# A mixture-of-experts and attention pipeline: a scatter in three gaps, late weights spread, and unread products behind each step

## The chip, the cores and the metric

One core of one Trainium2 chip. The metric is the device time of one execution in microseconds; where several runs are given it is their median. The kernel is written in Bass: every engine has its own instruction stream, and streams meet in semaphores alone. PE is TensorE, DVE VectorE, ACT ScalarE, POOL GpSimd; SP issues only DMAs, and ACT and POOL can issue DMAs too.

## What is computed

```python
h = _L0_tok_ref(x, ...)                   # layernorm, conv 1, 2, 3 with relu, layernorm, a 128 to 64 product
h = jnp.concatenate([h, txt], axis=1)     # 128 + 77 tokens for each of 128 batch elements, 64 wide
h = h + _L0_attn_ref(_layernorm(h), ...)  # gated linear attention with a running maximum (a scan over tokens)
h = h + _L0_ffn_ref(_layernorm(h), ...)   # 16 experts, top 2

def _L0_ffn_ref(x, gate_w, gate_b, w1, b1, w2, b2, gamma, beta):
    topk_vals, topk_idx = jax.lax.top_k(x @ gate_w + gate_b, K)
    topk_w = jax.nn.softmax(topk_vals, axis=-1)
    h = jax.nn.relu(jnp.einsum('bsh,ehf->bsef', x, w1) + b1)
    expert_out = jnp.einsum('bsef,efh->bseh', h, w2) + b2
    sel = jnp.take_along_axis(expert_out, topk_idx[:, :, :, None], axis=2)
    y = x + jnp.sum(topk_w[..., None] * sel, axis=2)
    return layernorm(y) * gamma + beta
```

## The kernel before

The batch is cut into 16 groups of 8 elements, and the work is a pipeline of 22 turns. In turn t the core computes conv 1 and 2 of group t, conv 3 of group t-1, the attention's first half of group t-2 and its second half of group t-3; in between it runs the experts of groups older than that. There is a convolution in turns 0 to 15 (and conv 3 in turn 16); from turn 16 on the pipeline drains. A turn has 12 places (0 to 11) at which PE may run an expert step.

One group is one segment of tokens. Its way through the experts: load_segment reads the gate's logits (L571 on), choose, take_offsets and assign on DVE find for every token its two experts and a row in a list sorted by expert (slot, L937), with counts that PE sums (count, L1590). POOL scatters the token rows to that list in DRAM (scatter, L1449): 13 columns of 128 tokens, 2 indirect DMAs for each, 26 in all. The list is read back as 11 x tiles of a segment (slots; 176 for the kernel). A step (expert_steps, L1596) is three things of three neighbouring slots: the hidden product (L1608, its relu on ACT L1255), the turning of an x tile (L1613, copied by ACT L1251), and the result product (L1619, copied by ACT L1260, bias added by DVE L953). The result is stored, and POOL gathers the rows back (gather, L1466), again 26 indirect DMAs. Then close_first on DVE (L955, the end of it L972) combines and finds the variance, close_root on ACT (L1095 on) takes its root, close_last finishes.

The convolutions read activations as two halves of 16 bits: ACT writes the high half (high, L1113) and POOL subtracts it from the full value for the low half (low, L1396). low(k, i) is the low half of the input to the convolution k+1 of group i (k = 3: the input to the last product, `res`). PE's conv waits for it, at L1510.

Expert weights are loaded per slot by load_experts (L552) as 4 pieces; for slots of the drain two of the four are issued on ACT (L560 and L561), behind whatever ACT does at that place. Late slots have 12 weight buffers rather than 4, some lying over tiles that are free by then (act, full, x_room, w_hi, w_lo).

The order of everything is made at build time. plan() (L47) walks turns and places and decides which step runs where, which gather and scatter goes into which of four gaps of POOL's program, where chunks close, and where weights are loaded. POOL's program for a turn is: low(2, t-1), gap A, low(1, t), gap B, low(0, t+1), gap C, low(3, t-1), gap D. Before the change gap A of a steady turn holds one gather and gap B one whole scatter. SEQ (L435 on) is the order in which PE's uses of three PSUM tiles called `double` follow each other; PE's loop over turns begins at L1621, DVE's at about L1000, ACT's at about L1290, SP's at about L625. The tiles conv_bank (two) serve only the convolutions.

## Time and profile before

| | us |
|---|---|
| median of 3 runs | 2164.64 (2164.54 to 2166.36) |
| the profiled execution | 2160.37 |
| its span on the core | 2158.5 |
| PE busy | 1735.2 (80%) |
| DVE busy | 1419.9 (66%) |
| ACT busy | 1219.3 (56%) |
| POOL busy | 1124.5 (52%) |
| DMA engines, mean over the span | 109 GB/s |

All rows further down come from the profiled execution, which is one run. A span is cut into 40 slices of 54 us in the page; a row of the waits tells how long an engine stood before a line and whose end ended it; a row of the timeline is one instruction, or several alike in a row (x3), with the idle time before it in brackets and what released it. "issue" means that the profile shows nothing that was waited for. DMA-issuing instructions are not counted as busy, save POOL's indirect ones.

### The profile page before, as it was taken

The numbers are of one execution on the slowest core, as the hardware profiler recorded it, in microseconds if no ns is written. First come the engines' busy times: TensorE is split into PE (matmuls) and PEld (weight loads), VectorE is DVE, ScalarE is ACT, GpSimd is POOL, SyncE is SP. The second block draws the span as 40 slices with busy tenths as digits, with TensorE's granted clock in tenths as the row PEclk, the third lists the DMA queues.
The fourth block names the chain that finished last, engine by engine and source line by source line (L and its number), as shares of the span: only waits on it lengthen the run. The fifth ranks groups of instructions, "written<-read, shape, count | busy, mean of one in ns | idle before, by whom it ended". The sixth has DMA issues, their size and how long they took to land. (4 is left out here: it accounts for less than half of the span.)

```text
span 2158.5 us, 33167 instructions
## 1 busy us (share of the span) xinstructions
PE 1735.2 (80%) x9872; PEld 1010.0 (47%) x9872; DVE 1419.9 (66%) x3080; ACT 1219.3 (56%) x2741; POOL 1124.5 (52%) x1036
## 2 busy tenths in 40 slices
PE   4688999698989898998989898989898846766440
PEld 1234444355555555454545454545455534545430
DVE  3345676657686968787878787777777672644124
ACT  2346576566666758485857575766666634533220
POOL 3111111616575757575756565656565767074755
PEclk9899999899999999898999999989998866755555
DMA  4000010234444444453535354444444646354621
GB/s 162 15 18 18 1 46 20 79 96 115 127 125 113 140 121 131 113 139 98 154 95 158 99 146 110 132 116 136 110 133 119 167 114 188 102 168 129 174 74 47
DMA packets 308435, 234.59 MB, mean 109 GB/s; under 512 B 98272, under 2 KB 290656, under 8 KB 308128
## 3 DMA queue, kind: packets, MB, share of 16 engines
q1 hardware_dynamic: 259528, 191.34, 31.2%
q0 software_dynamic: 26624, 26.93, 5.2%
q10 hardware_dynamic: 22104, 14.21, 2.4%
q8 instruction: 79, 1.29, 0.3%
q14 instruction: 100, 0.82, 0.1%
HBM read 169.67 MB, written 62.66 MB: 108 GB/s over the span
## 5 line engine op out<-in xcount | busy, mean ns | idle before, releaser
L1510 PE MATMUL conv_bank<-act,w_hi 128*128 128x512 f16 x2400 | 757.2, 398 | 138.5 <-POOL act L1396 121.8
L1449 POOL DMA_INDIRECT xs_dram<-rows,slot x416 | 495.9, 1192 | 210.3 <-issue 127.0
L1396 POOL TENSOR_TENSOR act<-full,act 128x512 f16<-128x512 f32 x128 | 152.2, 1215 | 623.8 <-ACT act L1113 623.5
L1510 PE MATMUL conv_bank<-act,w_lo 128*128 128x512 f16 x1200 | 475.0, 396 | 0.0
L1466 POOL DMA_INDIRECT got<-es_dram,slot x390 | 400.0, 1026 | 133.6 <-issue 116.5
L1510 PEld LDWEIGHTS conv_bank<-act,w_hi 128*128 128x128 f16 x2400 | 238.2, 102 | 451.7 <-issue 111.0
L1510 PEld LDWEIGHTS conv_bank<-act,w_lo 128*128 128x128 f16 x1200 | 121.1, 101 | 158.7 <-issue 23.9
L1126 ACT ACTIVATE x_room<-conv_bank,cb 128x512 f32<-128x512 f32 x48 | 32.9, 686 | 247.9 <-PE conv_bank L1510 247.9
L1255 ACT ACTIVATE hid<-double,expert 128x128 f32<-128x128 f32 x584 | 165.8, 375 | 0.0
L1251 ACT ACTIVATE xT<-double 128x256 f32<-128x256 f32 x176 | 66.4, 377 | 175.6 <-PE double L1619 144.3
L953 DVE TENSOR_TENSOR o_tile<-o_tile,expert 128x256 f32<-128x256 f32 x146 | 108.8, 745 | 81.3 <-ACT o_tile L1260 73.0
L1619 PE MATMUL double<-expert,hid 128*128 128x64 f32 x1168 | 162.2, 286 | 0.0
L1619 PEld LDWEIGHTS double<-expert,hid 128*128 128x128 f32 x1168 | 155.3, 207 | 2.9
L1608 PE MATMUL double<-xT,expert 64*128 64x128 f32 x1168 | 111.6, 312 | 49.9 <-issue 29.6
L1106 ACT ACTIVATE h<-h,shift,rstd 128x128 f32<-128x128 f32 x256 | 101.9, 485 | 71.9 <-DVE shift L760 71.9
L1608 PEld LDWEIGHTS double<-xT,expert 64*128 64x128 f32 x1168 | 82.9, 199 | 112.5 <-issue 75.9
L1106 ACT ACTIVATE x_room<-x_room,shift,rstd 128x192 f32<-128x192 f32 x256 | 128.7, 598 | 6.6 <-DVE shift L760 6.6
L1092 ACT ACTIVATE lnv<-var,eps 128x8 f32<-128x8 f32 x64 | 20.1, 315 | 179.4 <-DVE var L754 179.3
L748 DVE BATCH_NORM_STATS2 stats<-x_room 128x6 f32<-128x192 f32 x256 | 77.2, 375 | 61.2 <-ACT x_room L1126 51.8
L1613 PE MATMUL double<-ident,x_tile 128*128 128x128 f32 x352 | 85.4, 328 | 31.2 <-DMA x_tile<-xs_dram 31.2
L765 DVE TENSOR_TENSOR full<-x_room,gam 128x1536 f32<-128x1536 f32 x32 | 64.2, 2007 | 66.0 <-ACT x_room L1106 66.0
L766 DVE TENSOR_TENSOR full<-full,bet 128x1536 f32<-128x1536 f32 (+1 forms) x64 | 95.5, 1493 | 2.2
(260 smaller groups left out, 3211.3 us busy)
## 6 DMA issues: line engine op xcount, KB each, us to landing
expert<-in_experts SPq DMA_DIRECT2D x560, 128.5 KB
x_tile<-xs_dram SPq DMA_DIRECT2D x176, 128.0 KB
es_dram<-o_tile SPq DMA_DIRECT2D x176, 128.0 KB
x_room<-in_x SPq DMA_DIRECT2D x16, 768.0 KB, 4.5
stream<-tok_dram SPq DMA_DIRECT2D x16, 768.0 KB
tok_dram<-tm SPq DMA_DIRECT2D x13, 576.0 KB
xs_dram<-rows,slot POOLq DMA_INDIRECT x416
got<-es_dram,slot POOLq DMA_INDIRECT x390
```

The lines of the kernel that those rows point to most:

```text
L748: last = dve.bn_stats(stats[k][:, b, :], source(k, b))
L766: dve.tensor_tensor(full_of(k), full_of(k), gains(k, bet), ALU.add).then_inc(norm_ready[k], 1)
L953: dve.tensor_tensor(o[:, :, :], o[:, :, :], experts[WHICH[q]][:, :, 192:256], ALU.add).then_inc(expert_result_ready, 1)
L1106: last = act.activation(source(k, b), source(k, b), ACT.Identity, bias=shift[:, k, b:b + 1], scale=rstd[k][:, b:b + 1])
L1255: last = act.activation(hid[hidden % 2][:, n, :], tile[:, n % 2, 128 * (n // 2):128 * (n // 2) + 128], ACT.Relu, bias=experts[WHICH[hidden ...
L1396: last = pool.tensor_tensor(halves(k, 1)[:, w], full_of(k)[:, w], halves(k, 0)[:, w], ALU.subtract)
L1449: pool.indirect_dma_start(xs_dram[s.no % XR], bass.IndirectOffsetOnAxis(ap=slot[0:p, s.no % GR, m, col:col + 1], axis=0), rows[0:p, rows_a ...
L1466: pool.indirect_dma_start(got[BUFFER[c]][0:p, col - first, m, :], None, es_dram[s.no % ER][0:s.slots * QR], bass.IndirectOffsetOnAxis(ap=s ...
L1510: mm = pe.matmul(dst, wt[k][:, o:o + T], src[:, half, w_in, :, kh:kh + J], start=(n == 0), stop=(n == last_n))
L1608: mm = pe.matmul(tile[:, n % 2, at_:at_ + 128], wt[q, n, 0:128], xT[q, at_:at_ + 128], start=True, stop=True)
L1613: mm = pe.transpose(tile[:, 1, 256 + 128 * n:384 + 128 * n], x_tiles[turned_ % XRING][:, 2 * n:2 * n + 2, :].rearrange("p n f -> p (n f)") ...
L1619: mm = pe.matmul(tile[:, 0, 256 + 64 * n:320 + 64 * n], hid[result % 2][:, n, :], experts[WHICH[result]][:, n, 128:192], start=True, stop= ...
```

## The change

In plan() the scatter of turns before 16 gets room for 4, 18, 4 and 0 DMAs in gaps A, B, C and D, where it had none in A and 26 in B; it may begin in gap A of the turn in which its segment is routed for t below 16. The gather still goes first in gap A. From turn 16 on the order in a gap depends on the turn as before, but gathers may be let in earlier by closes that end earlier: for turns 16 and 17 a close at the turn's second point (close_first on DVE, close_root on ACT) now stands in the middle of the turn and not at its end. With the planner followed, turn 17 gets gather 11 in gap A, gather 12 in gap C and scatter 14 in gap D (before: gather 11, none, scatter 14), and turn 18 only scatter 15 (before gather 12 and scatter 15).

Late weights are loaded at 2 slots' worth in every 3 places, two and one in turn, and behind the other DMAs of their place: turn 17 starts with 2, 1, 2, 1 where it had 6, 1, 1, 2.

For segments routed in the middle of a turn, the counts are multiplied before the first two score products rather than after step 10, take_offsets stands right behind the choice, and ACT issues load_segment behind the eviction at place 8.

PE gets keep_busy(n): n products of 128x128 by 128x512 in 16 bits, written to conv_bank0, which nobody reads any more. From turn 17 on three of them stand behind each step (46 steps, 138 products), and 64 more ahead of the step that turns the first x tile of the last segment.

```diff
--- before.py
+++ after.py
@@ -84,18 +84,20 @@
                 c, pos = chunk_close, int(point[1])
                 if c < len(chunks) and c in gathered_at and gathered_at[c] < (t, pos) and (pos or t > NG + 3):
                     closes[t, pos] = c
-                    closed_at[c] = (t, 2 * pos if t < NG else 1 if pos == 0 else 4)
+                    closed_at[c] = (t, 2 * pos if t < NG + 2 else 1 if pos == 0 else 4)
                     finishes[(t, pos) if t > NG + 3 else (t + 1, 0)] = c
                     chunk_close += 1
             else:
                 gap = "ABCD".index(point)
-                room = (26, 26, 0, 0)[gap] if t < NG else 26
+                room = 26
+                scatter_room = (4, 18, 4, 0)[gap] if t < NG else 26
                 work = moves.setdefault((t, gap), [])
 
                 def scatter():
-                    nonlocal room, seg_scatter
+                    nonlocal room, scatter_room, seg_scatter
+                    room = min(room, scatter_room) if t >= NG else scatter_room
                     while room > 1 and seg_scatter < len(segs) and ((segs[seg_scatter].routed - 1, 3) if segs[seg_scatter].routed > NG
-                                                                    else (segs[seg_scatter].routed, 1)) <= (t, gap):
+                                                                    else (segs[seg_scatter].routed, int(t >= NG))) <= (t, gap):
                         s = segs[seg_scatter]
                         lo = s.width - scatter_left[s.no]
                         n = min(room // 2, s.width - lo)
@@ -126,11 +128,13 @@
                         if gather_left[c] == 0:
                             gathered_at[c] = (t, gap)
                             chunk_gather += 1
-                if gap == 1 or t >= NG + 3:
+                if t >= NG and (gap == 1 or t >= NG + 3):
                     scatter()
                     gather()
+                elif t >= NG or gap == 0:
+                    gather()
+                    scatter()
                 else:
-                    gather()
                     scatter()
         t += 1
     step_of = {x: k for k, (_, x, _) in enumerate(steps) if x is not None}
@@ -149,9 +153,9 @@
         if q < late_slot:
             weight = after(step_of.get(q - 1), opened - 2)
         else:
-            weight = after(None, max(LATE * PLACES, routed * PLACES, step_place[step_of[q]] - 6))
+            weight = (max(LATE * PLACES + (q - late_slot) * 2 // 3, routed * PLACES + (q - seg_of_slot[q].slot0) // 2, step_place[step_of[q]] - 6), 1 << 20)
             if before[q] is not None:
-                weight = max(weight, (out_place[before[q]] + 1, -1))
+                weight = max(weight, (out_place[before[q]] + 1, 1 << 20))
             if weight[0] >= (NG + 1) * PLACES:
                 act_weights.setdefault(weight[0], []).append(q)
         moved.setdefault(load[0], []).append((load[1], 0, q))
@@ -448,8 +452,8 @@
                ("f", 2, act_step_done, 0, 0), ("i", 2, act_step_done, 0, 0), ("k", 2, keys_ready, 1, 1),
                ("m7",), ("c31", 1, relu_done[3], 2, 2),
                ("tm0", 3, token_rows_copied, 2, 1), ("tm1", 3, token_rows_copied, 2, 2), ("lg", 3, logits_ready, 1, 1), ("m8",),
-               ("v", 2, values_ready, 1, 1), ("q", 2, queries_ready, 1, 1), ("o", 2, act_step_done, 0, 0), ("c20", 0, relu_done[2], 2, 1), ("m9",),
-               ("sc0", 2, masked_scores_ready, 4, 1), ("sc1", 2, masked_scores_ready, 4, 2), ("m10",), ("ct_last",),
+               ("v", 2, values_ready, 1, 1), ("q", 2, queries_ready, 1, 1), ("o", 2, act_step_done, 0, 0), ("c20", 0, relu_done[2], 2, 1), ("m9",), ("ct_last",),
+               ("sc0", 2, masked_scores_ready, 4, 1), ("sc1", 2, masked_scores_ready, 4, 2), ("m10",),
                ("sc2", 2, masked_scores_ready, 4, 3), ("sc3", 2, masked_scores_ready, 4, 4),
                ("c21", 0, relu_done[2], 2, 2), ("den", 2, act_step_done, 0, 0), ("m11",), ("vt", 2, turned_values_copied, 1, 1))
         PLACE, FREED, READ_AT, free_when = {}, {}, {}, {}
@@ -1032,7 +1036,7 @@
                 if on(t - 3):
                     normed2(t - 3)
                 bias_results(t, 6)
-                if (t, 1) in CLOSE and on(t):
+                if (t, 1) in CLOSE and t < NG + 2:
                     close_first(CLOSE[t, 1])
                 if on(t - 2):
                     gates(t - 2)
@@ -1050,6 +1054,8 @@
                     choose(s)
                 if on(t + 1):
                     norm_gains(0, t + 1, norm_lo_ready[2], t)
+                for s in routed_at(t, True):
+                    take_offsets(s)
                 if on(t - 2):
                     for n in range(2):
                         mask(t - 2, n)
@@ -1059,8 +1065,6 @@
                 if on(t - 2):
                     normalizer(t - 2)
                 bias_results(t, 10)
-                for s in routed_at(t, True):
-                    take_offsets(s)
                 if on(t - 2):
                     mask(t - 2, 2)
                     mask(t - 2, 3)
@@ -1073,7 +1077,7 @@
                 for s in routed_at(t, True):
                     assign(s)
                 bias_results(t, 11)
-                if (t, 1) in CLOSE and not on(t):
+                if (t, 1) in CLOSE and t >= NG + 2:
                     close_first(CLOSE[t, 1])
                 if (t, 1) in FINISH:
                     close_last(FINISH[t, 1])
@@ -1334,15 +1338,15 @@
                     relu(3, t - 1, 1)
                 if on(t - 3):
                     turned_copy(t - 3)
-                if (t, 1) in CLOSE and on(t):
+                if (t, 1) in CLOSE and t < NG + 2:
                     close_root(CLOSE[t, 1])
                 if on(t - 3) and t >= NG:
                     save(act, t - 3)
-                    for s in routed_at(t, True):
-                        load_segment(act, s)
                 if on(t + 1):
                     root(0, t + 1)
                 evict(t, 8)
+                for s in routed_at(t, True):
+                    load_segment(act, s)
                 if on(t + 1):
                     scale_rows(0, t + 1)
                 if on(t - 2):
@@ -1375,7 +1379,7 @@
                     values(t - 2)
                 if on(t - 1):
                     high(3, t - 1, result_turned, t - 1)
-                if (t, 1) in CLOSE and not on(t):
+                if (t, 1) in CLOSE and t >= NG + 2:
                     close_root(CLOSE[t, 1])
 
         @block.gpsimd
@@ -1593,10 +1597,17 @@
                 pe.matmul(tile[:, 0, 0:E], before[:, :], counts[:, :], start=True, stop=True)
                 pe.matmul(tile[:, 0, E:2 * E], all_ones[:, :], counts[:, :], start=True, stop=True).then_inc(offsets_made, 1)
 
+            def keep_busy(count):
+
+                for _ in range(count):
+                    pe.matmul(conv_bank[0][:, :], w_hi[1][:, 0:128], w_hi[1][:, 0:512], start=True, stop=True)
+
             def expert_steps(t, k):
 
                 for step in STEPS_AT.get(places(t, k), ()):
                     hidden, turned_, result = STEPS[step]
+                    if turned_ == SEGS[-1].slot0:
+                        keep_busy(64)
                     tile = take(pe, "step", step)
                     if hidden is not None:
                         wt = experts[WHICH[hidden]]
@@ -1619,8 +1630,12 @@
                             mm = pe.matmul(tile[:, 0, 256 + 64 * n:320 + 64 * n], hid[result % 2][:, n, :],
                                            experts[WHICH[result]][:, n, 128:192], start=True, stop=True)
                         mm.then_inc(expert_product_done, 1)
+                    if t > NG:
+                        keep_busy(3)
 
             for t in range(TURNS):
+                if t == NG + 1:
+                    pe.wait_ge(relu_done[3], 2 * NG)
                 if t == 2:
                     pe.wait_ge(patterns_made, PATTERNS)
                     pe.wait_ge(attn_constants_made, 1)
@@ -1686,12 +1701,12 @@
                 if on(t):
                     conv(2, t, 0)
                 expert_steps(t, 9)
+                for s in routed_at(t, True):
+                    count(s)
                 if on(t - 2):
                     for n in range(2):
                         scores(t - 2, n)
                 expert_steps(t, 10)
-                for s in routed_at(t, True):
-                    count(s)
                 if on(t - 2):
                     for n in range(2, 4):
                         scores(t - 2, n)
```

## Rows read from the trace of the kernel before

**Rows 1.** The page's slices of the span: TensorE's granted clock in tenths.

```profile
PEclk9899999899999999898999999989998866755555
```

**Rows 2.** Waits (engine line waited for: us in total, times, longest us).

```profile
POOL act L1396 <- ACT act L1113: 623.5, 37, 39.7
...
PE conv_bank L1510 <- POOL act L1396: 121.8, 15, 31.7
```

**Rows 3.** Windows: busy us of each engine, PEclk, DMA share, GB/s; turn 10 to 11.

```profile
1092.51:1205.41 112.90, 102.96 (x618) 58.98 (x618) 89.96 (x192) 75.25 (x171) 70.40 (x63) 0.95 0.46 126
```

**Rows 4.** Timeline of POOL around that turn (start us, us, what, idle before and releaser).

```profile
1117.04 1.00 POOL L1466 DMA_INDIRECT got<-es_dram,slot  x1 [0.15 <-issue]
...
1150.31 0.99 POOL L1466 DMA_INDIRECT got<-es_dram,slot  x1 [0.31 <-issue]
1158.25 4.18 POOL L1396 TENSOR_TENSOR act<-full,act 128x512 f16<-128x512 f32 x3 [6.96 <-ACT act L1113]
1162.60 1.81 POOL L1449 DMA_INDIRECT xs_dram<-rows,slot  x1 [0.17 <-issue]
...
1189.19 1.18 POOL L1449 DMA_INDIRECT xs_dram<-rows,slot  x1 [0.31 <-issue]
...
1202.17 3.18 POOL L1396 TENSOR_TENSOR act<-full,act 128x512 f16<-128x512 f32 x3
```

**Rows 5.** Timeline of PE: starts of turns 5, 6 and 11, and products behind it.

```profile
416.31 1.04 PE L1510 MATMUL conv_bank<-act,w_hi 128*128 128x512 f16 x2 [12.00 <-POOL act L1396]
...
525.72 1.04 PE L1510 MATMUL conv_bank<-act,w_hi 128*128 128x512 f16 x2 [6.49 <-POOL act L1396]
...
1205.41 1.04 PE L1510 MATMUL conv_bank<-act,w_hi 128*128 128x512 f16 x2 [7.04 <-POOL act L1396]
...
1206.66 1.06 PE L1510 MATMUL conv_bank<-act,w_hi 128*128 128x512 f16 x2
...
1210.12 0.60 PE L1510 MATMUL conv_bank<-act,w_hi 128*128 128x512 f16 x2
...
1210.77 0.59 PE L1510 MATMUL conv_bank<-act,w_hi 128*128 128x512 f16 x2
```

**Rows 6.** Timeline of ACT at the end of turn 10.

```profile
1195.30 3.19 ACT L1106 ACTIVATE h<-h,shift,rstd 128x128 f32<-128x128 f32 x8 [4.94 <-DVE shift L760]
...
1202.93 1.17 ACT L1113 ACTIVATE res<-full 128x512 f16<-128x512 f32 x2
```

**Rows 7.** Timeline of DVE at the end of turn 10.

```profile
1193.34 0.42 DVE L953 TENSOR_TENSOR o_tile<-o_tile,expert 128x256 f32<-128x256 f32 x1
...
1202.14 5.71 DVE L953 TENSOR_TENSOR o_tile<-o_tile,expert 128x256 f32<-128x256 f32 x1 [1.02 <-ACT o_tile L1260]
```

**Rows 8.** Windows, ten steps of the drain alone.

```profile
2025.00:2067.00 42.00, 32.18 (x168) 28.67 (x168) 4.45 (x10) 15.18 (x54) 22.48 (x24) 0.50 0.64 182
```

**Rows 9.** Timeline of POOL in the drain.

```profile
1890.07 1.01 POOL L1449 DMA_INDIRECT xs_dram<-rows,slot  x1 [57.85 <-DVE slot L937]
...
1986.19 1.01 POOL L1449 DMA_INDIRECT xs_dram<-rows,slot  x1 [25.18 <-DVE slot L937]
...
2071.12 0.95 POOL L1466 DMA_INDIRECT got<-es_dram,slot  x1 [16.64 <-DVE stream L964]
```

**Rows 10.** Timeline of PE in the drain.

```profile
1942.76 0.69 PE L1613 MATMUL double<-ident,x_tile 128*128 128x128 f32 x2 [3.30 <-DMA x_tile<-xs_dram]
...
2025.31 0.69 PE L1613 MATMUL double<-ident,x_tile 128*128 128x128 f32 x2 [14.35 <-DMA x_tile<-xs_dram]
...
2036.29 1.23 PE L1608 MATMUL double<-xT,expert 64*128 64x128 f32 x8 [0.60 <-issue]
...
2040.34 1.23 PE L1608 MATMUL double<-xT,expert 64*128 64x128 f32 x8 [0.60 <-issue]
```

**Rows 11.** Timeline of ACT in the drain.

```profile
1785.10 0.89 ACT L1202 ACTIVATE arena<-arena 128x820 f32<-128x820 f32 x1 [13.46 <-issue]
...
1899.58 0.31 ACT L1099 ACTIVATE y_rstd<-y_var,eps 128x13 f32<-128x13 f32 x1 [8.72 <-DVE y_var L972]
```

## The prediction

> **What bounds the kernel now.** I read the slices of the clock first, then the waits, then one steady turn as a window, then that turn's boundary engine by engine, then the end.
>
> The granted clock [rows 1] splits the span in two: 0.8 to 0.9 up to about 1950 us, then 0.5 to 0.6. So there is a steady part (turns 4 to 15, one group of the convolutions in each) and a drain (turns 16 to 21, no convolutions, experts alone).
>
> In a steady turn PE is busy 102.96 of 112.90 us, DVE 89.96, ACT 75.25, POOL 70.40 [rows 3]. So PE sets the pace with 9.9 us in which it is not. The waits name most of that: PE at L1510 behind POOL's subtraction L1396, 121.8 us in 15 waits [rows 2]. Nobody should be misled by the 623.5 us above it: that is POOL idle, which costs nothing.
>
> The boundary of turn 11 shows how the wait arises. POOL runs in order: a gather from 1117.04 whose last DMA is at 1150.31, 6.96 us idle, low(1) at 1158.25, all 26 scatter DMAs from 1162.60, and only then, at 1202.17, the low half for the next turn's first convolution [rows 4]. PE has nothing from about 1198.4 and starts at 1205.41 after 7.04 us of wait [rows 5]. And it then runs slowly: three products of 512 columns take 1.25 us (1205.41 to 1206.66) and later 0.65 us (1210.12 to 1210.77) [rows 5]. That is the 1.2 and the 2.4 GHz level; the slow stretch of 3.8 us costs about half of itself, some 2 us. Both together, 9.2 us, are the most that a boundary can give back.
>
> In the drain the steps run at the low clock, 4.05 us from one to the next (2036.29 to 2040.34), and PE stands at x tiles whose rows POOL has not scattered: 14.35 us at 2025.31, where the scatter began at 1986.19 behind a 25.18 us wait for its slots [rows 9, 10]. The tail is gathers of POOL from 2071.12 on [rows 9], and the combination behind them.
>
> **Part 1: the scatter in three parts, turns 4 to 15.** The 26 DMAs go 4 / 18 / 4: after the gather, after low(1), and after low(0). Nothing is added. The four in front need 4 x 1.26 = 5.1 us and meet 6.96 us of idle [rows 4], so low(1) keeps its time with 1.9 us to spare. Eighteen are then ahead of low(0): the nineteenth stood at 1189.19 [rows 4], so low(0) can start there instead of at 1202.17, 13 us sooner. The last four end near 1197.5, before the high half of the res step at 1202.93 [rows 6] that low(3) needs. So the 7.04 us wait goes, all of it.
>
> What is late next? DVE is the late one: ACT's scaling of conv 2's output stands 4.94 us for DVE's shift and starts at 1195.30, and its high half is done at 1204.1 [rows 6]. That chain reaches PE's turn_result some 9 us behind the new start of the convolution, so it doesn't hold PE at first, but ACT's and DVE's work after the boundary moves up only as far as they can. On top, low(0) now lies beside DVE's busiest stretch. DVE's L953, 0.42 us by itself at 1193.34, took 5.71 us under the two POOL subtractions at 1202.14 [rows 7]: a DVE addition beside a POOL subtraction may lose its whole length. Low(0) is 3.18 us alone and low(1), which has that company already, 4.18 us [rows 4]. I charge 2 us (bounds 0 and 4.2), and 2.2 us more because ACT and DVE regain only some 5 of the 9.2 us. **5 us per boundary**, bounds 0 and 9.2.
>
> On this the Trainium skill (SBUF — State Buffer, the reading of its diagram of two sides) says that a VectorE operation with two SBUF inputs and a reading GpSimd one exclude each other for a whole instruction. By that rule alone low(0) costs DVE its full 3.2 us. The trace agrees for L953 (5.71 against 0.42 us); low(1)'s one extra microsecond shows the loss can be small.
>
> Count: nine boundaries (6 to 7 up to 14 to 15) at 5 us, 45. The first boundary, 4 to 5, waited 12.00 us at 416.31 [rows 5] and its DVE chain was done before: 12 + 2 = 14. The second, 5 to 6, waited 6.49 us [rows 5] and has no close in DVE yet: 6.5 + 2 = 8.5. The last, 15 to 16, is held by low(3) soon after: 2.3. Sum 69.8, **-70 us**; with 0.5 to 9.2 per boundary in the nine and 20 elsewhere the bounds are -25 and -108.
>
> **Part 2: the drain.** Here the edits work against each other, and most are moves.
>
> (a) The closes of chunks 10 and 11 (turns 16, 17) stand now ahead of the gates instead of at the turn's end. The price of a close to what is behind it is the wait that ACT shows for it, 8.72 us at 1899.58 [rows 11]. In turn 16 it goes onto the attention chain that makes the slots of segment 13, and it may wait for the gather (34 us long: 1117.0 to 1151.3, [rows 4]): +11. In turn 17 the same stands before the gates and leaves the end: about +3 on segment 14's slots, -5 behind it.
>
> (b) The weights are spread. At the start of turn 17 ACT issues 12 half loads before its next exponential, which stands 13.46 us [rows 11], 1.12 us each. Eight of them move to later places: -9.
>
> (c) Gather 12 goes into gap C of turn 17, ahead of scatter 14 on the same queue. Scatter 14 began at 1890.07, after 57.85 us of waiting for its slots [rows 9]. Gather 12 can begin at about 1882, once its last result is stored, and lasts 26 x 1.25 = 33 us; the scatter then begins near 1915 and ends, 35 us on, near 1950 rather than 1925. The x tile that needs it was turned at 1942.76 after 3.30 us [rows 10]; it would be turned at about 1957.5. **+15** at this point. Queued behind that x tile are the steps of segment 14 and all that DVE does with their results. The same step leaves turn 18 without a gather, which nothing waited for. This +15 takes the place of (a) and (b): those 2 us are hidden under it.
>
> (d) load_segment on ACT behind the eviction, take_offsets ahead of the masks and the count ahead of two scores: these are moved waits with one answer. They save some 2 us on segment 15's slots; the slots come at +13 and scatter 15 too.
>
> (e) Unread products. A step gets 3 x 0.417 = 1.25 us at the low clock and has 0.60 us idle to hide it in [rows 5, 10]: 4.7 us for 4.05. At the high clock a step is about 2.1 us and 0.65 more, 2.7 us, though SP's loads for a step need about 3.25. The 64 ahead of segment 15's first x tile are 64 x 0.217 = 14 us (27 at the low clock) against the 14.35 us that PE waits there anyway [rows 10]. I take the high clock for the ten steps after it: they lasted 41 us and end at the earliest when gather 13, on POOL since, is over and gather 14 can start; that allows -9, not -13. Against it the steps of turns 17 and 18 gain little, as their ends wait for scatters. I take 0 for them.
>
> The Trainium skill (TensorE: Matmul & The Clock Gate, Part 1) says that the throttled clock is the resting state and that activity releases it. By that rule the products lift the ten steps. The trace agrees as far as it goes: granted clock 0.95 in a turn of convolutions [rows 3], 0.50 from 2025 to 2067 us with PE busy 32 of 42 us in short products [rows 8]; no row shows steps and wide products mixed.
>
> Drain: 13 (slots and scatter 15) - 9 (ten steps) = **+4 us**, tail unchanged; bounds -10 (clock lifted everywhere, gather 12 fitting in before the slots) and +25 (gather behind all, low clock, 64 products outlasting the wait by 13).
>
> **Sum.** -70 + 4 = -66. The profiled execution took 2160.37 us (span 2158.5), 4.3 below the median 2164.64 of the runs. So 2094 in its terms, and **2098.6 us** in the median's.
>
> **The rivals.**
> A. DVE takes the wait back. PE's 7 us return as ACT and DVE waits after the boundary, as DVE loses up to 4 us to the shared stretch. For: ACT's 4.94 us behind DVE's shift [rows 6], L953's 5.71. Against: 23 us of DVE idle in a turn, 112.90 less 89.96. Nine boundaries then give 0 to 2 each: 9 and 25 elsewhere, less 4 in the drain: 30, so 2135 (2125 to 2155).
> B. Everything is given back. 9 x 9.2 + 25 = 108, drain at 0: 2057 (2050 to 2070). For: only DVE's stall speaks against it. Against: PE would be busy 99% of a turn (102.96 of 103.7 us).
> C. Slower. One mechanism: POOL's order. The four DMAs in gap A push low(1), and through it conv 2, when DVE stalls stretch them to more than 1.74 us each (then they pass the 6.96 us; the first scatter DMA took 1.81 us and the wait behind it 0.30 [rows 4]), which returns the boundary's gain; and gather 12 before scatter 14 costs its whole 33 us rather than 15, since the x tile is the next thing that everybody waits for. It decides once the boundaries give under 3 us each: 0 to 27 gained, 33 lost: 2165 to 2185, middle 2174.
> D. The unread products do not lift the clock. The 9 us are not gained and the 64 outlast their wait by 13: 2121. If some 25 steps that nothing else holds pay 0.65 us each as well, 16 more: 2137.
> E. The change is none: PE's wait stays, as the products that are late are those of low(3), not low(0). PE's wait at 1205.41 is put down to L1396, and low(0) ends at 1205.35, so this is the weakest: 2165.
>
> **Chances.** Forecast (2080 to 2120) 0.43; D 0.09; B 0.12; A 0.24; C 0.08; E 0.04. The range 2065 to 2145 leaves out two thirds of B, C, E and a sixth of A: 0.08 + 0.08 + 0.04, about 2 in 10 with A's end (0.04). 0.2% is 4.3 us, about what a measurement of this kernel can tell from none. Faster 0.88, same 0.04, slower 0.08.
>
> **What the next profile would show.** Part 1: "PE L1510 <- POOL L1396" falls from 121.8 us to under 20; a turn lasts 108 instead of 112.9 us; low(0) starts right behind the nineteenth DMA and lasts over 3.5 us. In A a turn stays at 112 with new PE waits on ACT's or DVE's lines. Part 2: POOL shows gather 12 in front of scatter 14 and an x tile turned 15 us later against the turn's start; the ten last steps 3.3 to 3.7 us apart and a granted clock above 0.7 there. The forecast is wrong if PE waits for an x tile in the steady turns, or if low(1) moves.

## The result and the profile after

The changed kernel takes 2132.2 us (median of 4 runs, 2126.0 to 2138.81) beside 2164.59 us of the kernel before: ratio 0.9859, 95% interval 0.9819 to 0.9898. It is faster, by 32 us where 66 were forecast, and inside the range. Its profiled execution took 2126.0 us, the span 2124.0.

The page's slices of the changed kernel, as [rows 1]:

```profile
PEclk9899999999999999999999899999997977866675
```

The clock no longer stays at half in the drain. The waits (columns as in [rows 2]), after and then two of before:

```profile
PE double L1624 <- DMA x_tile<-xs_dram: 56.6, 7, 34.5
...
PE conv_bank L1514 <- POOL act L1400: 41.2, 5, 32.3
...
PE double L1538 <- DVE arena L828: 26.7, 11, 4.1
...
PE double L1523 <- POOL res L1400: 16.3, 10, 2.9
```

```profile
PE double L1613 <- DMA x_tile<-xs_dram: 31.2, 6, 14.4
...
PE double L1519 <- POOL res L1396: 6.0, 4, 2.9
```

L1514 is the convolutions' product, L1400 POOL's subtraction (L1510 and L1396 before). Of the 41.2 us that PE waits for it, 32.3 are one wait at the start of the kernel, which the kernel before has too (31.7 in [rows 2]): from turn 6 on this wait is gone. One new name stands there, DVE's L828, and two waits have grown: the one behind the res half, and the one behind an x tile. A turn, as in [rows 3]:

```profile
868.27:979.70 111.43, 104.86 (x618) 60.46 (x617) 89.98 (x192) 75.26 (x172) 70.08 (x63) 0.94 0.47 127
979.70:1090.00 110.30, 103.71 (x620) 60.02 (x619) 89.94 (x192) 75.20 (x172) 70.61 (x62) 0.95 0.47 127
1090.00:1198.72 108.72, 105.26 (x618) 60.58 (x617) 88.85 (x192) 75.14 (x172) 75.03 (x62) 0.94 0.49 131
1198.72:1308.87 110.15, 102.17 (x618) 59.35 (x617) 90.04 (x192) 75.28 (x172) 70.42 (x62) 0.96 0.47 129
1308.87:1420.09 111.22, 104.72 (x618) 60.37 (x617) 89.94 (x192) 75.25 (x172) 69.84 (x62) 0.95 0.47 127
```

These turns last 110.4 us in the mean (551.82 / 5). The turn of [rows 3] lasted 112.90, and the mean of the nine from turn 6 on was 113.3 before (1019.66 / 9); 108 was forecast. What came in for the wait is in one boundary, first on POOL, then DVE, then PE (timelines of the changed kernel, turn 8 to 9; the turn that ends at 1205.41 in [rows 4 to 7] is the eleventh, so the convolution there is turn 12's):

```profile
802.06 4.03 POOL L1400 TENSOR_TENSOR act<-full,act 128x512 f16<-128x512 f32 x3
...
832.58 3.18 POOL L1400 TENSOR_TENSOR act<-full,act 128x512 f16<-128x512 f32 x3
835.93 0.99 POOL L1453 DMA_INDIRECT xs_dram<-rows,slot  x1 [0.17 <-issue]
...
851.29 1.18 POOL L1400 TENSOR_TENSOR res<-full,res 128x512 f16<-128x512 f32 x1 [9.55 <-ACT res L1117]
```

```profile
830.56 1.63 DVE L752 BATCH_NORM_STATS2 stats<-h 128x6 f32<-128x128 f32 x8
832.22 3.58 DVE L755 TENSOR_TENSOR spread<-stats 128x16 f32<-128x16 f32 x1
835.73 0.16 DVE L756 TENSOR_TENSOR gap<-stats 128x8 f32<-128x8 f32 x1
...
837.63 1.87 DVE L826 TENSOR_TENSOR_SCAN arena<-arena 128x820 f32<-128x820 f32 x1
839.53 1.01 DVE L828 TENSOR_TENSOR arena<-arena 128x820 f32<-128x820 f32 x1
```

```profile
840.60 1.65 PE L1538 MATMUL double<-arena,total 128*128 128x410 f32 x4 [2.49 <-DVE arena L828]
842.17 0.71 PE L1619 MATMUL double<-xT,expert 64*128 64x128 f32 x8
...
853.64 1.07 PE L1523 MATMUL double<-ident,res 128*128 128x128 f16 x16 [1.22 <-POOL res L1400]
...
858.61 1.63 PE L1573 MATMUL double<-st,vt 77*64 77x77 f32 x24 [1.33 <-ACT arena L1137]
861.90 1.23 PE L1619 MATMUL double<-xT,expert 64*128 64x128 f32 x8 [1.67 <-issue]
...
869.24 1.06 PE L1514 MATMUL conv_bank<-act,w_hi 128*128 128x512 f16 x2
```

Low(0) runs right behind its eighteen DMAs, 832.58 to 835.76. DVE's L755, a sum over 128x16 values that takes 0.18 us elsewhere, lasts 3.58 us and ends as low(0) ends. So DVE's product n times q (L828), at the end of a chain with no gap, comes 3.40 us late; PE stands 2.49 us for it, then 1.22 us for the res half, 1.33 us for ACT's turned values: 5.04 us for the 7.04 that are gone. The low clock is still there too. The convolution's own start is rid of it (0.59 us for two products at 844.64), but it comes behind the waits, from 861.90 to 870.5 (1.06 us for two products at 869.24).

This is so at eight of the ten boundaries from turn 5 to turn 15. At the other two, 5 to 6 and 11 to 12, low(0) begins when L755 is through and meets DVE's scan (POOL, DVE, PE):

```profile
1165.48 5.54 POOL L1400 TENSOR_TENSOR act<-full,act 128x512 f16<-128x512 f32 x3
```

```profile
1163.63 0.17 DVE L755 TENSOR_TENSOR spread<-stats 128x16 f32<-128x16 f32 x1
...
1165.60 2.72 DVE L826 TENSOR_TENSOR_SCAN arena<-arena 128x820 f32<-128x820 f32 x1
```

```profile
1170.12 1.65 PE L1538 MATMUL double<-arena,total 128*128 128x410 f32 x4 [0.60 <-DVE arena L828]
```

There POOL loses too, 5.54 us for 3.18, and the scan takes 2.72 us for 1.87. PE stands 0.60 us for L828 instead of 2.49, and this turn (the third window, 108.72 us) is the shortest of the five.

Next the drain of the changed kernel, POOL and then PE:

```profile
1838.37 0.95 POOL L1470 DMA_INDIRECT got<-es_dram,slot  x1 [41.30 <-DMA es_dram<-o_tile]
...
1871.82 0.99 POOL L1470 DMA_INDIRECT got<-es_dram,slot  x1 [0.31 <-issue]
1873.11 1.01 POOL L1453 DMA_INDIRECT xs_dram<-rows,slot  x1 [0.30 <-issue]
```

```profile
1909.44 0.69 PE L1624 MATMUL double<-ident,x_tile 128*128 128x128 f32 x2 [34.52 <-DMA x_tile<-xs_dram]
```

and DVE's last operation for the slots of segment 14:

```profile
1843.36 0.24 DVE L941 TENSOR_TENSOR slot<-row_i,high_i 128x13 uint32<-128x13 uint32 x1
```

Gather 12 waits on POOL for its last stored result from 1797 to 1838.37 and then runs to 1872.8; only then scatter 14 may start, although its slots were made at 1843.6. PE stands 34.52 us for the x tile.

By the last low(2) both kernels can be cut in two. Before, it starts at 1675.32 and 483.2 us follow to the end of the span. After, it starts at 1635.25 and 488.8 follow. So the part up to there gained 40 us, and the drain lost 6.

### The profile page after: what moved, and what is told of

It reads as the page before. It is cut to its first block and busy times, and to the rows that moved or that the text cites. A ratio compares the mean times of both kernels' runs of the same rounds, so it can differ in the third digit from the quotient of the medians.

```text
span 2124.0 us, 33571 instructions
## 1 busy us (share of the span) xinstructions
PE 1758.6 (83%) x10074; PEld 1010.2 (48%) x10074; DVE 1422.6 (67%) x3080; ACT 1219.6 (57%) x2741; POOL 1122.8 (53%) x1036
## 3 DMA queue, kind: packets, MB, share of 16 engines
q8 instruction: 80, 1.31, 0.3%
## 5 line engine op out<-in xcount | busy, mean ns | idle before, releaser
L1514 PE MATMUL conv_bank<-act,w_hi 128*128 128x512 f16 x2400 | 738.4, 390 | 57.8 <-POOL act L1400 41.2
L1514 PE MATMUL conv_bank<-act,w_lo 128*128 128x512 f16 x1200 | 465.5, 388 | 0.0
L1514 PEld LDWEIGHTS conv_bank<-act,w_hi 128*128 128x128 f16 x2400 | 235.0, 100 | 357.8 <-issue 90.8
L1400 POOL TENSOR_TENSOR act<-full,act 128x512 f16<-128x512 f32 x128 | 156.1, 1246 | 454.4 <-ACT act L1117 453.9
L1514 PEld LDWEIGHTS conv_bank<-act,w_lo 128*128 128x128 f16 x1200 | 118.9, 99 | 152.4 <-issue 12.7
L1619 PE MATMUL double<-xT,expert 64*128 64x128 f32 x1168 | 116.9, 324 | 32.4 <-issue 16.1
L957 DVE TENSOR_TENSOR o_tile<-o_tile,expert 128x256 f32<-128x256 f32 x146 | 62.9, 431 | 76.3 <-ACT o_tile L1264 76.2
L1400 POOL TENSOR_TENSOR res<-full,res 128x512 f16<-128x512 f32 x32 | 36.5, 1160 | 137.0 <-ACT res L1117 136.9
L769 DVE TENSOR_TENSOR full<-x_room,gam 128x1536 f32<-128x1536 f32 x32 | 64.2, 2007 | 66.0 <-ACT x_room L1110 66.0
```

Source lines behind the costliest of these rows:

```text
L769: c.link(dve.tensor_tensor(full_of(k), whole(k), gains(k, gam), ALU.mult))
L1400: last = pool.tensor_tensor(halves(k, 1)[:, w], full_of(k)[:, w], halves(k, 0)[:, w], ALU.subtract)
L1514: mm = pe.matmul(dst, wt[k][:, o:o + T], src[:, half, w_in, :, kh:kh + J], start=(n == 0), stop=(n == last_n))
L1619: mm = pe.matmul(tile[:, n % 2, at_:at_ + 128], wt[q, n, 0:128], xT[q, at_:at_ + 128], start=True, stop=True)
```

## The experiments

Each kernel's ratio is to the kernel before on the same chip, with the 95% interval. "Drain" is the time from the last low(2) to the end of the span in its profiled execution, "scatter 14, 15" how long after that low(2) each begins; all are differences of starts in the POOL timeline. One profiled execution scatters by several us, so small differences of that column prove nothing by themselves.

| run | median us | ratio | drain | scatter 14 | scatter 15 |
|---|---|---|---|---|---|
| before | | 1 | 483.2 | 215 | 311 |
| changed | 2132.2 | 0.9859 (0.9819 to 0.9898) | 488.8 | 238 | 318 |
| x1 steady split alone | 2123.2 | 0.9821 (0.9795 to 0.9848) | 481.7 | 213 | 310 |
| x2 drain edits alone | 2169.98 | 1.0038 (1.0020 to 1.0056) | 495.0 | 239 | 319 |
| x3 cut 4, 20, 2 | 2118.96 | 0.9804 (0.9778 to 0.9830) | 495.0 | 240 | 319 |
| x4 cut 4, 22, 0 | 2103.39 | 0.9728 (0.9706 to 0.9751) | 492.0 | 238 | 318 |
| x5 changed again | 2129.48 | 0.9870 (0.9851 to 0.9888) | 487.8 | 238 | 318 |
| x6 no products | 2134.88 | 0.9893 (0.9870 to 0.9917) | 497.6 | 240 | 319 |
| x7 no 64 | 2131.49 | 0.9875 (0.9857 to 0.9894) | 492.2 | 239 | 320 |
| x8 gather 12 later | 2108.89 | 0.9770 (0.9753 to 0.9787) | 469.5 | 211 | 296 |
| x9 x4 and x8 | 2080.22 | 0.9623 (0.9610 to 0.9636) | 469.3 | 210 | 295 |
| x10 x8, weights back | 2103.84 | 0.9733 (0.9714 to 0.9752) | 463.8 | 212 | 297 |
| x11 x8, closes back | 2118.36 | 0.9794 (0.9778 to 0.9810) | 471.9 | 206 | 301 |
| x12 x8, routing back | 2112.03 | 0.9757 (0.9742 to 0.9771) | 472.4 | 210 | 296 |
| x13 x9, weights back | 2078.9 | 0.9631 (0.9608 to 0.9654) | 464.2 | 212 | 297 |
| x14 x13, no products | 2082.99 | 0.9645 (0.9623 to 0.9668) | 473.3 | 214 | 301 |

**The two halves apart.** x1 is the kernel before with only the steady part of the edit to plan(); x2 is the changed kernel with that part taken out.

```diff
@@ x1, on the kernel before
-                room = (26, 26, 0, 0)[gap] if t < NG else 26
+                room = 26
+                scatter_room = (4, 18, 4, 0)[gap] if t < NG else 26
...
+                elif t >= NG or gap == 0:
+                    gather()
+                    scatter()
                 else:
-                    gather()
                     scatter()
```

> The kernel before with nothing but the scatter in three parts (4, 18, 4) in turns 4 to 15. Theory (the steady gain of about 40 us and the drain's cost of about 5 us are independent): some 40 us under the kernel before, 5 under the changed one, about 2124. Rival (late weights, count and load order are part of the steady gain): under 25 us gained, about 2140 or more.

> The changed kernel with the scatter of turns 4 to 15 put back in one part; what is left are all edits to the drain. Theory: 5 us slower than the kernel before, 2165 to 2172, drain of 489 us from the last low(2) to the end against 483. Rival (the drain edits do gain, and only the steady phase ended worse): faster than before by 3 or more.

x1 comes to 39 us under the kernel before and x2 to 8 above it. Their sum, 31, is what the changed kernel gains (32, and 30 in x5). The split alone is the better kernel, by 6 us beside x5 below in the medians and 11 by the ratios; the edits to the drain, taken together, cost.

**Where low(0) lies.** If low(0) costs by stopping DVE, a later place helps; if it costs PE by being late, or if earlier is better for PE, a later place hurts.

```diff
@@ x3, on the changed kernel
-                scatter_room = (4, 18, 4, 0)[gap] if t < NG else 26
+                scatter_room = (4, 20, 2, 0)[gap] if t < NG else 26
@@ x4, on the changed kernel
-                scatter_room = (4, 18, 4, 0)[gap] if t < NG else 26
+                scatter_room = (4, 22, 0, 0)[gap] if t < NG else 26
```

> The changed kernel with the scatter cut 4, 20, 2: low(0) begins some 2.5 us later. Theory (DVE stands still for as long as low(0) runs: the 0.18 us operation L755 took 3.58 us, and the n times q product of DVE, L828, comes late, for which PE stands 2.49 us): the subtraction now meets DVE's scan, part of it behind L828's place; PE's wait for L828 falls to 0.3 to 2 us, a turn lasts 0.5 to 2 us less, 5 to 20 us under the changed kernel. Rival (the stall is not due to where low(0) lies, earlier is better for PE): the same or up to 10 us slower.

> The changed kernel with the scatter cut 4, 22, 0: low(0) begins some 5 us later, near 5.6 us after ACT has its high half, when DVE is done with L828. Theory (DVE stands still as long as low(0) runs): PE's wait for L828 is gone, the first convolution finds its low half at most 1 us late, turns last about 108.5 us instead of 110.5, 15 to 25 us under the changed kernel. Rival (any delay of low(0) is paid by PE, as in the kernel before): slower by 1 to 3 us a turn, 10 to 30 us.

Both fall as the stall predicts: by the ratios 12 to 14 us less than the changed kernel for two DMAs more ahead of low(0), 28 to 31 us less for four more, which is more than the 15 to 25 expected. Turns last 109.1 us in x3 and 108.2 in x4, in the mean of nine. DVE in x3 (low(0) from 941.77 to 945.26):

```profile
939.13 1.87 DVE L826 TENSOR_TENSOR_SCAN arena<-arena 128x820 f32<-128x820 f32 x1
941.03 1.01 DVE L828 TENSOR_TENSOR arena<-arena 128x820 f32<-128x820 f32 x1
941.96 1.31 DVE L957 TENSOR_TENSOR o_tile<-o_tile,expert 128x256 f32<-128x256 f32 x1
943.19 0.57 DVE L835 TENSOR_TENSOR st<-double,causal 128x410 f32<-128x410 f32 x1
```

and in x4, with POOL and the wait of PE at the start of the turn:

```profile
939.24 0.17 DVE L755 TENSOR_TENSOR spread<-stats 128x16 f32<-128x16 f32 x1
...
943.10 1.01 DVE L828 TENSOR_TENSOR arena<-arena 128x820 f32<-128x820 f32 x1
...
949.27 2.78 DVE L769 TENSOR_TENSOR full<-h,gam 128x1024 f32<-128x1024 f32 x1 [2.32 <-issue]
```

```profile
945.62 2.13 POOL L1453 DMA_INDIRECT xs_dram<-rows,slot  x1 [0.30 <-issue]
947.79 3.17 POOL L1400 TENSOR_TENSOR act<-full,act 128x512 f16<-128x512 f32 x3
```

```profile
951.02 0.60 PE L1514 MATMUL conv_bank<-act,w_hi 128*128 128x512 f16 x2 [1.96 <-POOL act L1400]
...
952.88 1.06 PE L1514 MATMUL conv_bank<-act,w_hi 128*128 128x512 f16 x2
```

In x4 L755 takes its 0.17 us and L828 ends before low(0) begins. Low(0) meets DVE only in L769, 2.78 us instead of 1.23, which holds nobody at once. PE waits 1.96 us for low(0) (at most 1 was expected), and the waits for L828, the res half and the turned values are all gone; in x3 the last two are still there, 1.57 and 1.33 us. The convolution's first two products go at the high clock (0.60 us, where [rows 5] has 1.04), but the low one follows from 951.68 to 955.3, 3.6 us of it where the kernel before has 4.5 (1205.41 to 1209.9). The first sentence of my theory for x3 was partly wrong on the place: L828 was clear of the subtraction already, and L957 took 1.31 us for 0.42, but DVE's operations with one operand from PSUM (L835) ran beside it at their 0.57 us.

The Trainium skill (SBUF — State Buffer, Who interferes with whom) says that a VectorE instruction with two SBUF inputs contends with a GpSimd instruction that reads SBUF, and that one with at most one SBUF input doesn't, outside the modes in which VectorE uses two ports. The trace agrees: L755 and L957 were held, L835 was not. For how long differs: low(0) is three instructions of about 1.06 us in a row, and L755 stood through all three, L957 in x3 for 0.89 us.

**Gather 12.**

```diff
@@ x8, on the changed kernel
-                    closed_at[c] = (t, 2 * pos if t < NG + 2 else 1 if pos == 0 else 4)
+                    closed_at[c] = (t, 2 * pos if t < NG else 1 if pos == 0 else 4)
```

> The changed kernel with gather 12 back in gap A of turn 18, behind scatter 14, and nothing else changed. Theory (gather 12 ahead of scatter 14 holds the x tile of segment 14, for which PE stands 34.52 us; slots are ready some 15 to 20 us before the scatter begins): PE's wait for that x tile falls under 20 us, scatter 14 starts 15 us sooner, the whole 7 to 15 us faster than the changed kernel. Rival (the wait is given back at chunk 12's close or at segment 15's slots): within 3 us.

> The changed kernel itself, for comparison on the same chip as the three beside it. Both theories: 2125 to 2136.

x8 is 20.6 us faster than the changed kernel beside it, more than expected. Its POOL and PE:

```profile
1850.27 1.23 POOL L1453 DMA_INDIRECT xs_dram<-rows,slot  x1 [47.86 <-DMA rows<-tok_dram]
...
1935.20 1.01 POOL L1453 DMA_INDIRECT xs_dram<-rows,slot  x1 [16.12 <-PE double L1624]
```

```profile
1889.76 0.69 PE L1624 MATMUL double<-ident,x_tile 128*128 128x128 f32 x2 [11.90 <-DMA x_tile<-xs_dram]
```

Scatter 14 starts 211 us after the last low(2) where it was 238, PE's wait is 11.90 us where it was 34.52, scatter 15 starts 22 us sooner, and the end comes 18 us sooner than in x5. Gather 12, now behind scatter 14 again, delays nothing.

**The unread products.**

```diff
@@ x6, on the changed kernel; x7 takes away the first two lines alone, x14 takes away all from x13
-                    if turned_ == SEGS[-1].slot0:
-                        keep_busy(64)
...
-                    if t > NG:
-                        keep_busy(3)
```

> The changed kernel without any unread product (neither the three behind a step nor the 64). Theory (the ten last steps took 41.5 us with them as without, since half of them ran at the low clock with 0.6 us more each and half at the high one; and what ends the drain are transfers): within 4 us of the changed kernel, granted clock near 0.5 from the last scatter on. Rival (the products pay for the +5 of the drain's other edits): slower by 8 us or more. Second rival (they are pure cost, as PE is in the way of the x tile's turning): faster by 5 or more.

> The changed kernel without the 64 products, with the three behind each step. Theory (the 64 lie in a wait for segment 15's first x tile and only set the clock of the steps behind it): within 3 us; the first of the ten steps at the low clock. Rival (they outlast the wait): 3 to 8 us faster.

The windows of 45 us behind scatter 15, first with the products (the changed kernel, whose 64 ended at 1989.0), then without (x6):

```profile
1990.00:2035.00 45.00, 34.81 (x202) 24.27 (x202) 5.55 (x10) 15.19 (x54) 24.45 (x26) 0.70 0.68 197
```

```profile
1990.00:2035.00 45.00, 27.71 (x144) 24.51 (x144) 2.97 (x7) 13.38 (x48) 24.52 (x26) 0.50 0.68 191
```

They do lift the clock, from 0.50 to 0.70. That is a mixture: in the changed kernel's steps behind scatter 15 the first go at the low clock and the later ones at the high clock:

```profile
2003.27 1.23 PE L1619 MATMUL double<-xT,expert 64*128 64x128 f32 x8
...
2007.92 1.23 PE L1619 MATMUL double<-xT,expert 64*128 64x128 f32 x8
...
2023.58 0.72 PE L1619 MATMUL double<-xT,full 64*128 64x128 f32 x8
...
2026.27 0.71 PE L1619 MATMUL double<-xT,full 64*128 64x128 f32 x8
```

4.65 us from one step to the next at the low clock (4.05 without products, [rows 10]), 2.69 at the high clock. Gather 14 has to wait for what these steps release: from the first DMA of gather 13 to the end of gather 14 it is 88.4 us without products (1989.70 to 2078.13) and 81.8 with them (1989.77 to 2071.54). But this measure scatters as much from one profiled execution to another: kernels with products lie between 78.7 (x10) and 87.8 (x12), and the kernel before, which has none, takes 82.8. In the medians the products are worth 5.4 us, between what the theory (within 4) and its rival (8 or more) had, and the intervals of x5 and x6 overlap. The 64 alone: 2.0 us, not told from nothing.

The Trainium skill (TensorE: Matmul & The Clock Gate, Part 1) has the throttled clock as the resting state which activity releases; the two windows agree.

**The rest of the drain, one edit at a time,** each put back to its form in the kernel before, on x8.

```diff
@@ x10, weights (x13 has the same on x9)
-            weight = (max(LATE * PLACES + (q - late_slot) * 2 // 3, routed * PLACES + (q - seg_of_slot[q].slot0) // 2, step_place[step_of[q]] - 6), 1 << 20)
+            weight = after(None, max(LATE * PLACES, routed * PLACES, step_place[step_of[q]] - 6))
...
@@ x11, closes; the same for close_root and for t >= NG + 2
-                if (t, 1) in CLOSE and t < NG + 2:
+                if (t, 1) in CLOSE and on(t):
@@ x12, load_segment; count and take_offsets likewise
                     save(act, t - 3)
+                    for s in routed_at(t, True):
+                        load_segment(act, s)
...
                 evict(t, 8)
-                for s in routed_at(t, True):
-                    load_segment(act, s)
```

> Gather 12 behind scatter 14, and the late weights loaded as in the kernel before (12 half loads of ACT at the start of turn 17). Against the kernel of run x8 (ratio 0.977). Theory (the 14.3 us of ACT and PE at the start of turn 17 come back and nothing hides them now): 5 to 12 us slower than x8, ratio 0.979 to 0.983. Rival (weights are hidden under the gather's and close's chain): within 3 us.

> Gather 12 behind scatter 14, and the closes of chunks 10 and 11 at the end of their turns as in the kernel before. Theory (an early close only adds 8.7 us to the chain of gates and slots, and has no purpose once gather 12 is not let in early): 0 to 8 us faster than x8, segment 13's scatter up to 10 us sooner after the last low(2). Rival (it takes a close off the end of turn 17, ahead of the next turn's work): 3 to 8 us slower.

> Gather 12 behind scatter 14, and count, take_offsets and load_segment at their places in the kernel before. Theory (they bring segment 15's slots forward by the wait of 7 us that ACT had in front of its copy): 2 to 8 us slower than x8. Rival (something else is last for the slots): within 2 us.

These ran on another chip than x8, so the ratios are compared. x10 went the other way than the theory: 8 us faster (0.9733 for 0.9770, intervals that just miss each other), not slower. x11 is 5 us slower, on the rival's side, with overlapping intervals; its five runs lie between 2105.72 and 2123.46, and the fastest, which was profiled, is faster than any of x8. Its profile has scatter 13, of which the theory spoke, and scatter 14 5 us sooner than x8 (89 for 94, 206 for 211), and scatter 15 at 301, 5 later: an early close seems to cost the first ones and help the second, as the theory said of the one and the rival of the other. x12 is 3 us faster with overlapping intervals, where 2 to 8 slower was expected: moving count, take_offsets and load_segment did nothing that can be told.

What x8 has in its drain is still worth something beside the kernel before: 14 us in the profiled execution (469.5 for 483.2), 11 by the ratios of x8 and x1. Of these the closes have some 5 and the products 4 to 5, each with overlapping intervals; no run here shows more of where they come from.

**Together.** x9 has both edits that helped, x13 the old weights as well, x14 no products.

```diff
@@ x9, on x8
-                scatter_room = (4, 18, 4, 0)[gap] if t < NG else 26
+                scatter_room = (4, 22, 0, 0)[gap] if t < NG else 26
```

> Both single edits that helped, on the changed kernel: the scatter cut 4, 22, 0 and gather 12 behind scatter 14. Theory (steady part and drain are independent, -27 and -20): ratio to the kernel before 0.963 to 0.967, about 2085. Rival (they share a gain): 0.970 or more.

> The scatter cut 4, 22, 0, gather 12 behind scatter 14, late weights as in the kernel before, the rest as changed. Theory (the spread of the weights costs 4 to 8 us, most in the ten steps behind scatter 15, whose x tiles then wait behind fewer loads on SP, and is independent of the steady part): 4 to 8 us less than x9 (2080.22), ratio 0.957 to 0.961, and 464 us from the last low(2) to the end. Rival (x10's gain was scatter of the clock): within 2 us of x9.

> As x13, without the unread products. Theory (they shorten the steps behind scatter 15 by lifting the clock from 0.5, by 8 to 10 us, whatever the order of the weights): 5 to 12 us slower than x13, with two gathers 86 to 88 us long (from the first DMA of gather 13 to the last of gather 14) against 79. Rival (they only repair what the spread weights spoil): within 3 us of x13.

x9 takes 2080.2 us, 3.8% less than the kernel before and some 50 us less than the changed one (49 by the medians of x9 and x5, 53 by the ratios), about the sum of the two, 29 and 20.6 (0.9623, where 0.963 to 0.967 was expected): the two gains are independent. x13 lies within 2 us of it, so x10's 8 us for the weights did not come back, although the profiled drain again is 464 us. Whether the spread costs anything stays open. x14 is 4 us slower than x13, intervals overlapping, where the theory had 5 to 12 and the rival at most 3; the two gathers take 82.5 us (1945.14 to 2027.60) and not the 86 to 88 expected, where x13 has 79.1. So with either order of the weights the pair of kernels with and without products differs in the same direction, by 4 to 5 us in the median; I take a gain of that size as likely, not as shown.

## Why the prediction was right and wrong

**What bounds a turn: right.** PE's wait for low(0) was the bound, and it is gone with the split. x1 shows that the split is the whole gain.

**Low(1) keeps its time, the last four DMAs fit ahead of the res half: right.** Low(1) follows at 1.67 us of idle in four of the turns 6 to 15 and directly behind the DMAs in the other six (802.06, 0.24 us after ACT's half is done), and PE shows no wait from it.

**The price of low(0) beside DVE: the step that failed.** I charged 2 us for it, between 0 and 4.2, because low(1) loses only 1 us beside DVE. It was 3.40 us at eight of ten boundaries: within the bounds, but the whole length of low(0). What made the difference is what DVE has at hand in that moment: L755 with two inputs in SBUF. The row of L953 (5.71 for 0.42 us) was the nearer row, and so were the 3.2 us that the prediction worked out from the Trainium skill (SBUF — State Buffer) and set aside. I also had the next thing that is late wrong: I named the chain to turn_result, and the first that PE waits for is n times q (L828), 2.49 us, ahead of it. I had looked at what follows the convolution's start, not at the DVE operations that PE needs between the new place of low(0) and that start.

**Five us for a boundary: mis-sized.** The nine boundaries gave 2.9 us each, 26.2 in all (from low(2) of turn 6 to that of turn 15: 547.85 to 1567.51 before, 536.94 to 1530.38 after) where 45 were in the sum. Of the 9.2 us at stake in each, 4.2 were charged and 6.3 did not come. In the mean of the five windows PE still stands 6.2 us a turn ([rows 3]: 9.9), for the three waits above all. And it is busy 104.1 us ([rows 3]: 102.96): the low clock did not go but moved, so the 2 us that it was to give back stayed away. The first boundary gave 10.2 for 14, the second 3.6 for 8.5, the last 2.9 for 2.3; 2.8 went the other way before turn 4. -40 in place of -70, and this is nearly the whole miss.

**The drain at +4: near in its sum (+5.6 in the profiled execution; x2 says +8 with the interval 4 to 12), not in its terms, so that the sum was luck.** Gather 12 ahead of scatter 14 was the largest term and right in its sign and mechanism: scatter 14 began 238 us after the last low(2), 240 were forecast. But the x tile behind it was turned 274 us after low(2) where the kernel before had 267, so 7 us later and not 15. Beside x8, where it stands behind the scatter, the gather costs 20.6 us. So the other edits to the drain gain the 11 to 14 us that x8 has over the kernel before. The sum had +13 and -9 in their place: both too small, with opposite signs. What I had missed is that scatter 15 is behind it as well (22 us sooner in x8). Scatter 15 was to come 13 us late and came 7.5. The -9 for the ten steps: two profiled pairs say 7 and 3 (88.4 to 81.8, 82.5 to 79.1), medians 4 to 5, and neither is clear of the scatter. The weights' -9 did not reach the end: putting them back cost nothing in x10 and x13, as the text had it (hidden under gather 12), but x8 took the gather away and nothing showed from under it.

**Rival A** was the closest to what happened in number (2135) and half in mechanism: PE's wait came back in 5.04 of 7.04 us through DVE and ACT. I gave it 0.24. B and E did not happen. Of C the second half did, gather 12 at 20 of its 33 us; its first half, a low(1) that is pushed, did not, and so the boundaries' gain stood. (C's own terms, 0 to 27 gained and 33 lost, add up to 2171 to 2198, not 2165 to 2185.) In D the clock was to stay low; it was lifted in part, and the 64 took 16.86 us with the three ahead of them and did not outlast the wait, of which 3.17 us were left.

**The signs to look for:** PE behind L1400 fell to 41.2 and not under 20, since I had forgotten that 31.7 of the 121.8 lie in the kernel's start. Low(0) did start where the nineteenth DMA had stood, but took 3.18 us and not over 3.5 at all but two boundaries: it was DVE that lost. A turn lasted 110.4 us, between the forecast's 108 and A's 112. Steps at 3.3 to 3.7 us were a mean that no step has: 4.65 and 2.69.

## What to carry to other kernels

When an operation of POOL is moved, list what DVE runs at its new place and how many of those have two inputs in SBUF: each such one may stop for as long as POOL works (3.40 us for three subtractions here, 0.89 in another place), and it counts if anything is late behind it. A move that goes too far early can cost as much as one too late; here four DMAs more in front were worth 29 us. When two moves are made at once on a queue that runs in order, price each by what then stands behind it: a gather that nobody waits for, put ahead of a scatter that everybody waits for, cost 20 us here and hid the 11 to 14 us that the other edits to the drain gain together.

## What the runs showed of the hardware

A DVE operation of 0.18 us with two inputs in SBUF stopped for 3.40 us beside three POOL subtractions of together 3.18 us; POOL lost nothing (832.58 in the changed kernel). Where the same subtractions met a DVE scan and the product behind it, both sides lost: 5.54 us for POOL's 3.18, 2.72 for the scan's 1.87 (1165.48). Beside the subtractions of x3 (941.77 to 945.26) DVE operations with one operand from PSUM kept their 0.57 us. With three unread products behind each step the granted clock of 45 us was 0.70, without them 0.50; it was made of runs of steps at either level (2.69 and 4.65 us apart).
